# Attention products with v: two key tiles in one block every second slot, and a new placement of the surrounding units

## What was changed

The products with v run in odd slots only, two key tiles to a block of 16 recorded matmuls, after place A. Place C goes; the units have new slots in A and E. The linear layer's products no longer go through `shared` in two units but all into `scores[1]`, emptied by VectorE in one go; its transposed input (`xqT`) is copied by VectorE in one instruction instead of by ScalarE in two. Rotation, casts, rests and the stack loads have other slots, the layer-norm sums of the next batch lie in two slots instead of one, and ScalarE copies `y_acc` later in the slot.

```diff
-LOAD_X, LN1_STATS, LN1_APPLY = -37, -34, -27
-ROPE_Q, ROPE_K = -20, -17
-TAKE_PART = ((-17, -14), (-13, -12))
-REST = ((-15, -13), (-12, -12))
-STACK = ((-14, -13), (-12, -11), (-10, -10))
+LOAD_X, LN1_FIRST, LN1_SECOND, LN1_APPLY = -38, -34, -33, -27
+ROPE_Q, ROPE_K = -22, -19
+TAKE_PART = ((-18, -17), (-15, -14))
+REST = ((-17, -16), (-15, -14))
+STACK = ((-16, -15), (-14, -13), (-13, -12))
...
-SCALE_Y = 27
+SCALE_Y = 29
...
-    [("xT", 0, -24, A), ("xT", 1, -24, E)]
-    + [("q", n, -21 + n // 2, (A, E)[n % 2]) for n in range(4)]
-    + [("k", n, -19 + n, E) for n in range(4)]
-    + [("v", n, -12 + n, E) for n in range(3)] + [("v", 3, -9, A)]
+    [("xT", 0, -26, E), ("xT", 1, -25, E)]
+    + [("q", n, *at) for n, at in enumerate(((-24, A), (-24, E), (-23, E), (-22, A)))]
+    + [("k", n, *at) for n, at in enumerate(((-21, E), (-20, A), (-20, E), (-19, E)))]
+    + [("v", n, *at) for n, at in enumerate(((-13, E), (-12, A), (-12, E), (-11, E)))]
     + [("maxT", g, 4 * g - 3, A) for g in range(QUADS)]
-    + [("wo", n, *at) for n, at in enumerate(((33, E), (34, E), (35, A), (35, E)))]
-    + [("xqT", 0, 41, C)]
-    + [("ffn", 0, 42, A), ("ffn", 1, 42, E)]
+    + [("wo", n, *at) for n, at in enumerate(((32, E), (33, E), (34, A), (34, E)))]
+    + [("xqT", 0, 42, E)]
...
+def pair_of_slot(slot):
+    g, rest = divmod((slot - 4) % 16, 4)
+    return (g, rest // 2, 4 * g + 4 + rest) if rest % 2 else None
...
             def slot(s):
                 exp(s, 0)
+                exp(s, 1)
+                unit(s, A)
+                take_parts(s, 0)
+                take_parts(s, 1)
+                exp(s, 2)
                 for g in range(QUADS):
...
                         nc.scalar.copy(y_quad[:, g % 2, :], y_acc[:, :]).then_inc(y_moved, 1)
-                exp(s, 1)
-                unit(s, A)
-                take_parts(s, 0)
-                exp(s, 2)
-                unit(s, C)
-                take_parts(s, 1)
                 exp(s, 3)
-                rest_of_xqT(s)
                 unit(s, E)
...
+            def ffn(s):
+                b = batch_at(s, FFN)
+                if b is None:
+                    return
+                wait(pe, rowmax_done, rows_before(s))
+                wait(pe, shared_free, filled("xqT", 0, b))
+                wait(pe, ffn_moved, b)
+                for n in range(TT):
+                    for k in range(KT):
+                        last = nc.tensor.matmul(scores[1][:, n // 2, n % 2 * D:(n % 2 + 1) * D], xqT[:, k, n * P:(n + 1) * P],
+                                                rhs_q[:, k, :], start=(k == 0), stop=(k == KT - 1))
+                    if n % 2:
+                        last.then_inc(ffn_full, 1)
...
-                for j in range(4):
-                    h = 4 * g + j
-                    last = nc.tensor.matmul(y_acc[LANE * j:LANE * j + VW, :], v_ones[:, b % 2, kt, h, :],
-                                            probs[:, h % 8, kt, :], start=(kt == 0), stop=(kt == TT - 1))
-                if kt == TT - 1:
+                for kt in (2 * pair, 2 * pair + 1):
+                    for j in range(4):
+                        h = 4 * g + j
+                        last = nc.tensor.matmul(y_acc[LANE * j:LANE * j + VW, :], v_ones[:, b % 2, kt, h, :],
+                                                probs[:, h % 8, kt, :], start=(kt == 0), stop=(kt == TT - 1))
+                if pair == 1:
                     last.then_inc(pv_done, 1)
...
             def slot(s):
                 transposed_scores(s, 0)
                 row_scores(s, 0)
                 transposed_scores(s, 1)
-                products_with_v(s, False)
+                ffn(s)
                 unit(s, A)
+                products_with_v(s)
                 transposed_scores(s, 2)
                 row_scores(s, 1)
-                products_with_v(s, True)
-                unit(s, C)
                 transposed_scores(s, 3)
                 unit(s, E)
```

More of the change, by code:

```diff
@@ L33 @@
 ROPE_BASE = 10000.0
-LOAD_X, LN1_STATS, LN1_APPLY = -37, -34, -27
-ROPE_Q, ROPE_K = -20, -17
-TAKE_PART = ((-17, -14), (-13, -12))
-REST = ((-15, -13), (-12, -12))
-STACK = ((-14, -13), (-12, -11), (-10, -10))
+LOAD_X, LN1_FIRST, LN1_SECOND, LN1_APPLY = -38, -34, -33, -27
[3 more added lines that the diff above has]
+STACK = ((-16, -15), (-14, -13), (-13, -12))
 ROWMAX = -7
 GATHER, RECIP, PUT, SPREAD = (14, 21), (16, 24), (18, 25), (23, 26)
-SCALE_Y = 27
+SCALE_Y = 29
 PUT_MAX = -2
-LOAD_RES, ADD_BO = 28, 30
-LN2_REUSE, LN2_FIRST, LN2_SECOND, LN2_APPLY = 31, 34, 35, 36
+LOAD_RES, ADD_BO = 28, 31
+LN2_REUSE, LN2_FIRST, LN2_SECOND, LN2_APPLY = 32, 34, 35, 36
 QUANT_MAX, QUANT_ROUND = 39, 40
-FINAL_ADD, STORE = 43, 44
+FFN = 43
+FINAL_ADD, STORE = 44, 45
 AHEAD = ("xT", "q", "k", "v")
-A, C, E = range(3)
+A, E = range(2)
 UNITS = (
-    [("xT", 0, -24, A), ("xT", 1, -24, E)]
-    + [("q", n, -21 + n // 2, (A, E)[n % 2]) for n in range(4)]
-    + [("k", n, -19 + n, E) for n in range(4)]
-    + [("v", n, -12 + n, E) for n in range(3)] + [("v", 3, -9, A)]
+    [("xT", 0, -26, E), ("xT", 1, -25, E)]
+    + [("q", n, *at) for n, at in enumerate(((-24, A), (-24, E), (-23, E), (-22, A)))]
+    + [("k", n, *at) for n, at in enumerate(((-21, E), (-20, A), (-20, E), (-19, E)))]
+    + [("v", n, *at) for n, at in enumerate(((-13, E), (-12, A), (-12, E), (-11, E)))]
     + [("maxT", g, 4 * g - 3, A) for g in range(QUADS)]
-    + [("wo", n, *at) for n, at in enumerate(((33, E), (34, E), (35, A), (35, E)))]
-    + [("xqT", 0, 41, C)]
-    + [("ffn", 0, 42, A), ("ffn", 1, 42, E)]
+    + [("wo", n, *at) for n, at in enumerate(((32, E), (33, E), (34, A), (34, E)))]
+    + [("xqT", 0, 42, E)]
 )
-RHS_UNITS = [("rhs", 0, 1, E), ("rhs", 1, 3, E), ("rhs", 2, 9, C)]
+RHS_UNITS = [("rhs", 0, 2, A), ("rhs", 1, 6, A), ("rhs", 2, 10, E)]
 FIRST, END = LOAD_X + 16, 16 * (B - 1) + STORE + 1
@@ L74, in place @@
     if b == B - 1 and offset > GATHER[1] + 1:
-        offset -= 2 if offset <= SCALE_Y else 6
+        offset -= 2 if offset <= SPREAD[1] else 4 if offset == SCALE_Y else 6
     return 16 * b + offset
@@ L108, in wait, with rows_before @@
         eng.wait_ge(sem, value)
-def quad_step(slot):
-    g, kt = divmod((slot - 4) % 16, 4)
-    return g, kt, 4 * g + 4 + kt
+def pair_of_slot(slot):
+    g, rest = divmod((slot - 4) % 16, 4)
+    return (g, rest // 2, 4 * g + 4 + rest) if rest % 2 else None
+def rows_before(slot):
+    return min(2 * (slot - ROWMAX), 2 * H * B)
 def build(nc, x, wq, bq, wk, bk, wv, bv, wo, bo, rhs, cos, sin, recips, out):
@@ L224, in build @@
         ln1_done = sem("ln1_done")
+        ffn_full = sem("ffn_full")
+        ffn_moved = sem("ffn_moved")
         shared_full = sem("shared_full")
@@ L430, in slot @@
                     nc.gpsimd.tensor_scalar(xq[:, :, :], rows[:, :, :], 1.0, -ROUND, ALU.mult, ALU.add).then_inc(xq_done, 1)
[L431 to L436, removed]
                 b = batch_at(s, FINAL_ADD)
                 if b is not None:
-                    wait(pool, shared_free, filled("ffn", 1, b))
+                    wait(pool, ffn_moved, b + 1)
                     nc.gpsimd.tensor_tensor(ffn_rows(b)[:, :, :], residual(b)[:, :, :], ffn_rows(b)[:, :, :], ALU.add).then_inc(final_done, 1)
@@ L458, in slot @@
                     nc.gpsimd.tensor_tensor(second, rope[:, which, 2, :], second, ALU.add).then_inc(rope_done, 1)
+                b = batch_at(s, ADD_BO)
+                if b is not None:
+                    wait(pool, res_loaded, 16 * (b + 1))
+                    for n in range(TT):
+                        last = nc.gpsimd.tensor_tensor(residual(b)[:, n, :], residual(b)[:, n, :], bo_all[:, :], ALU.add)
+                    last.then_inc(res_bias, 1)
             for s in range(FIRST, END):
@@ L517, in unit @@
                 found = UNIT_AT.get((s, pos))
-                if found is None or found[0] not in ("xT", "q", "k", "maxT", "xqT"):
+                if found is None or found[0] not in ("xT", "q", "k", "maxT"):
                     return
@@ L535, in unit @@
                     nc.scalar.mul(maxparts[:, 0, :], shared[0:4 * TT, 0:P], -1.0).then_inc(max_rounded, 1)
[L536 to L543, removed]
             def exp(s, kt):
@@ L689, in unit @@
                 found = UNIT_AT.get((s, pos))
-                if found is None or found[0] not in ("v", "maxT", "wo", "ffn", "rhs"):
+                if found is None or found[0] not in ("v", "maxT", "wo", "xqT", "rhs"):
                     return
@@ L714, in unit, with move_ffn @@
                     nc.vector.tensor_tensor(part, shared[:, 0:D], part, ALU.add).then_inc(shared_free, 1)
-                elif name == "ffn":
-                    for u in range(2):
+                elif name == "xqT":
+                    nc.vector.tensor_copy(xqT[:, :, :], shared[:, :].bitcast(BF16).rearrange("p (k t) -> p k t", k=KT)).then_inc(shared_free, 1)
+            def move_ffn(s):
+                b = batch_at(s, FFN)
+                if b is not None:
```

(55 more changed lines are left out.)

## What the kernel has to compute

```python
x = x + attention(layernorm(x))            # q, k, v projections with biases, rotation of q and k,
                                           # softmax(q k^T / 4) v per head, output projection wo
f = layernorm(x)
s = max(abs(f), axis=-1) / 127; r = max(abs(rhs), axis=0) / 127
x = x + (round(f / s) @ round(rhs / r)) * s * r
```

## The kernel as it stood

| | |
|---|---|
| median of three runs | 1145.11 us (1145.06 to 1147.58) |
| profiled execution | 1148.35 us, span 1146.3 us |
| TensorE busy | 1043.1 us, 91% |
| VectorE busy | 846.7 us, 74% |
| ScalarE busy | 761.7 us, 66% |
| GpSimd busy | 612.6 us, 53% |
| DMA moved | 97.07 MB |
| granted TensorE clock | 0.964 of full, mean |

### Its profile

One profiled execution on the slowest core, in us unless ns is written; L12 is line 12 of the kernel. 1 busy time (PEld: TensorE's weight loads), 2 busy tenths in 40 slices (PEclk: granted clock), 3 DMA queues, 4 the chain that ended last, 5 costly groups with the idle time before them and its releaser, 6 DMA issues.

```text
span 1146.3 us, 16323 instructions
## 1 busy us (share of the span) xinstructions
PE 1043.1 (91%) x5562; PEld 438.8 (38%) x5562; DVE 846.7 (74%) x1162; ACT 761.7 (66%) x1465; POOL 612.6 (53%) x663
## 2 busy tenths in 40 slices
PE   5469999999999999999999999999999999999732
PEld 2133434444444444444444444444444444423211
DVE  5597777778778787778778787778778787788232
ACT  1147777777676777777676777777676777777600
POOL 2262444756475765756475765756474765621243
PEclk9589999999999999999999999999999999999965
DMA  4312042432424243433324243433324241420220
GB/s 117 123 56 65 21 132 57 126 80 89 108 60 107 58 124 75 125 82 92 105 62 105 58 124 75 124 80 94 105 60 108 56 125 57 125 63 21 57 65 18
DMA packets 95427, 97.07 MB, mean 85 GB/s; under 512 B 15602, under 2 KB 90994, under 8 KB 95346
## 3 DMA queue, kind: packets, MB, share of 16 engines
q1 hardware_dynamic: 92034, 93.16, 29.7%
q10 hardware_dynamic: 3312, 2.89, 0.8%
HBM read 27.27 MB, written 8.91 MB: 32 GB/s over the span
## 4 chain that ended last, share of the span: by engine, by line
PE 75%; DVE 11%; ACT 5%; issue 4%; DMA 2%; POOL 2%; SPq 1%; POOLq 0%; ACTq 0%; DVEq 0%
PE y_acc L950 19%; PE scoresT L917 17%; PE scores L932 15%; PE shared L901 12%; PE shared L892 8%; DVE rowmax L734 5%; ACT probs L554 3%; DVE f_amax L799 2%; DVE f L717 1%; PE shared L858 1%; PE shared L885 1%; SPq L272 1%; ACT xqT L538 1%; DVE y_recip L787 1%; DMA q_stack<-parts 1%
## 5 line engine op out<-in xcount | busy, mean ns | idle before, releaser
L734 DVE TENSOR_REDUCE rowmax<-scores 128x2 f32<-128x1024 f32 x512 | 618.4, 1218 | 152.2 <-PE scores L932 150.2
L554 ACT ACTIVATE probs<-scoresT 128x512 f32<-128x512 f32 x1024 | 598.1, 601 | 176.7 <-PE scoresT L917 163.1
L917 PE MATMUL scoresT<-q_stack,k_stack 98*128 98x512 bf16 x1024 | 387.7, 383 | 17.5 <-ACT probs L554 13.3
L932 PE MATMUL scores<-k_stack,q_stack 96*128 96x512 bf16 x1024 | 308.9, 383 | 10.6 <-DVE rowmax L734 7.4
L950 PE MATMUL y_acc<-probs,v_ones 128*17 128x512 f32 x2048 | 269.5, 598 | 1.7 <-ACT y_quad L580 1.7
L917 PEld LDWEIGHTS scoresT<-q_stack,k_stack 98*128 98x128 bf16 x1024 | 97.8, 97 | 234.6 <-ACT probs L554 170.0
L932 PEld LDWEIGHTS scores<-k_stack,q_stack 96*128 96x128 bf16 x1024 | 100.6, 99 | 109.0 <-DVE rowmax L734 12.8
L530 ACT ACTIVATE qk<-shared,bqk 128x256 f32<-128x256 f32 x120 | 57.2, 477 | 59.6 <-PE shared L892 59.6
L441 POOL TENSOR_TENSOR f<-x,f 128x1024 f32<-128x1024 f32 x15 | 35.8, 2390 | 112.0 <-DVE f L717 112.0
L414 POOL TENSOR_TENSOR parts<-qk,parts 128x1024 bf16<-128x1024 f32 x30 | 63.9, 2131 | 58.6 <-ACT parts L568 58.6
L454 POOL TENSOR_TENSOR parts<-qk,sin_sb 128x512 f32<-128x512 f32 x30 | 38.5, 1283 | 97.1 <-ACT qk L530 97.1
(11 more groups left out here) (104 smaller groups left out, 915.7 us busy)
## 6 DMA issues: line engine op xcount, KB each, us to landing
q_stack<-parts SPq DMA_DIRECT2D x192, 128.0 KB
k_stack<-parts SPq DMA_DIRECT2D x186, 128.0 KB
xn<-in_L_attn_x_dram SPq DMA_DIRECT2D x16, 512.0 KB, 7.9
y_raw<-y_quad SPq DMA_DIRECT2D x128, 64.0 KB
yT<-recips SPq DMA_DIRECT2D x32, 256.0 KB
x<-in_L_attn_x_dram SPq DMA_DIRECT2D x15, 512.0 KB, 4.1
out_dram<-f SPq DMA_DIRECT2D x15, 512.0 KB, 5.1
q_stack<-maxparts SPq DMA_DIRECT2D x128, 4.0 KB, 1.7
```

The costliest lines, as they stand in the source:

```text
L554: nc.scalar.activation(probs[:, h % 8, kt, :], scoresT[kt % 2][:, :], ACT.Exp, scale=SCALE).then_inc(exp_done, 1)
L734: nc.vector.tensor_reduce(rowmax[:, g % 2, col:col + 2], scores[pair][:, :, :], AX.X, ALU.max).then_inc(rowmax_done, 1)
L917: nc.tensor.matmul(scoresT[kt % 2][:, :], k_stack[:, b % 2, h, kt * P:(kt + 1) * P], q_stack[:, b % 2, h, :], start=True, stop=True).then_ ...
L932: last = nc.tensor.matmul(scores[pair][:, u, :], q_stack[0:ROWS, b % 2, h, qt * P:(qt + 1) * P], k_stack[0:ROWS, b % 2, h, :], start=True, ...
```

## Forecast, written ahead of the run

TensorE, busy for 91% of the span, was taken to set the pace. From 1145.1 us, 27 saved and 6 charged gave about 1124, and some wait relief 1122 us, range 1104 to 1138.

## On the chip

Run time went up by 1.9%.

The changed kernel takes 1168.05 us (1165.72 to 1169.8, four runs) against 1145.09 us before: a ratio of 1.0194, 95% interval 1.0182 to 1.0206. It is slower by 23 us where 23 us less was forecast.

The account below looks back on a forecast made before the run.

Parts of the forecast that it names:

- The saving of the pairing: Products with v: two key tiles in one block pay about 0.21 us once, 128 entries fewer, about 27 us saved.
- a term taken off TensorE reaches the end unless the new order starves it: TensorE, busy 91% of the span: work taken off it in every batch should shorten the kernel, unless starved.
- the charge for starving TensorE in the even slots: Even slots lose 0.99 us of TensorE work, ScalarE keeps four exponentials; about 0.4 us net in 15 batches, 6 us.
- the two score banks and the odd slot behind hide most of the difference: Slot 14, TensorE 1.76 us against ScalarE 3.64 us: two score banks and lag into the odd slot hide part.
- remove little streaming; they move waits: Half-bank units, the FFN's move into a score bank and other rotation slots: little streaming removed, waits moved; no size given.
- some of the waits of before go: Some waits of the kernel before disappear; some wait relief takes the forecast from about 1124 to 1122 us.
- With fill and drain unchanged: Start and end of the kernel: assumed unchanged beside the 6 us charge for even slots.
- The strongest way to the other side: Two-bank coupling absorbs nothing: slot 14 and three other even slots cost 47 us against 27 saved, 1165 us; slower 0.08.

## Looking back

### Why the prediction was wrong

The forecast was 23 us less than before, and the kernel took 23 us more. The main cause of the loss is that the new order starves TensorE of more than the change takes off it. Take the distances from one start to the next in TensorE's records: its stream, the sum of the shortest usual ones, fell by 2.0 us in each of the twelve steady batches, and the gaps, what the distances are longer, rose by 3.27 us, from 2.37 to 5.64. Most of the gaps lie at two places that the new placement made. The first casts of q and k moved from slots 15 and 2 of a batch into slots 14 and 15, the k casts ahead of a rotation that had not ended (2.79 us of gaps a batch, none there before), and the linear layer's products moved into a bank that row maxima still held (1.01 us, 0.11 before). With the casts moved on into slots 15, 1, 3 and 5 the kernel took 1154.09 us, with the maxima made ahead of the `xqT` copy as well 1144.57 us, against 1168.05 us changed and 1145.09 us before.

Each half of the change is slow by itself. The pairing alone, put into the kernel before, took 1163.88 us, with its added gaps in other slots. The new placement alone, with one key tile in every slot, took 1186.68 us, some 16 us of it lost to a lower clock (an estimate: ten batches took 68.0 us where two without a fall of the clock took 66.4). So the two places explain the gaps of the kernel with both halves; they do not make the pairing harmless in any order.

- The saving of the pairing, put at 0.21 us a block and 27 us in all: near right. Two single steps took 2.14 us with their entries, the block takes 1.93 us, and the busy time of the products with v fell from 269.5 to 248.0 us. The Trainium skill's page TensorEngine Tiling (Array Packing), Key Properties, says that a change of tiling mode drains the engine. The trace fits this in that each entry that is left out brings about 0.2 us; no run here tells the drain from the rest of that time.
- That a term taken off TensorE reaches the end unless the new order starves it: the saving did leave the stream, and the condition decided the outcome. In the kernel before with only the pairing added the stream was 1.55 us less a batch and the gaps 2.64 us more, 1.87 us of these in even slots.
- The failed step is the charge for starving TensorE in the even slots, "about 0.4 us net in 15 batches, 6 us" against 27 us saved. The gaps rose by 3.27 us a batch in the steady part, eight times as much. Slot 14 had been seen, with 1.76 us of TensorE work against 3.64 us of ScalarE work, and the prediction let the two score banks and the odd slot behind hide most of the difference of 1.88 us; 1.50 us of gap stayed in slot 14. Another 1.29 us in slot 15 were not in the sum: the casts of k waited 24.9 us in all for GpSimd's rotation (6.3 us before), a chain of four operations that ends 5.75 us after the last k unit is emptied. The same 24.9 us, and 2.56 us of gaps in slots 14 and 15, appear when the products with v are made one key tile a slot: a cost of the places, without any pairing. Taking that wait away is not enough, though: with the casts behind the fourth exponential it fell to 4.1 us, the gaps moved on into slots 0 and 1, and the time was 1163.3 us.
- That the moved units, rotation and linear layer "remove little streaming; they move waits", and that some of the waits of before go: new ones came, and they were larger. The linear layer's products in `scores[1]` waited for maxima, 13.6 us in all, and with the maxima made earlier the time fell by 6.1 us. Two v units in one slot without products with v left 0.74 us of gap in slot 4 (0.20 before).
- "With fill and drain unchanged" missed too. From slot 6 of batch 14 on no projections are left to make, most even slots hold only scores, and the last two batches grew by 2.9 and 5.2 us; filling up to the first batch and draining behind the last gave back 3.8 us. The last batch takes 53.1 us before the change and 53.1 us with the new places and one key tile in every slot, 55.6 us with the pairing alone and 58.3 us with both: there the new places cost only together with the pairing.
- The strongest way to the other side, 1165 us with 3.1 us a batch lost to starving, came within about 3 us of the result and near the 3.27 us measured, but partly by luck: it had slot 14 lose 1.9 us and three other even slots 0.4 us each, where slots 15 and 11 are among the three largest. It was given a chance of 0.08 for all that is slower.

What stays open: why gaps of 4.20 us a batch remain with both edits. 1.33 us of them lie in slot 1, where the trace shows VectorE late with the first output-projection unit; whether another place for that would bring the kernel under the one before by the full 2 us a batch was not tried.

### What to carry to other kernels

A saving on the bottleneck engine counts only if every slot still gives it as much work as the others need in that slot: make the table of work by slot and engine for the new order, and follow each moved operation back to the end of what it reads, with durations, before crediting the sum. An operation that waits on its engine ahead of the one that feeds the bottleneck hands its wait on (here 1.54 us of ScalarE, then 1.14 us of TensorE); put it where the bottleneck has a long block of its own work. Measure gaps from start to start, since busy time can rise while work falls (by 3.7 us with the pairing alone).

### What the runs showed of the hardware that was not expected

GpSimd's product with the sine table that waits for the last unit of q or k (line 460 of the changed kernel) took 1.27 us in 17 records, all 15 of q and two of k, and 1.85 us in the other 13 of k. These 13 are the ones that ran beside VectorE's product `yT` (line 800), which had begun 0.50 us earlier and overlapped them for 0.72 us in the median. In the kernel before, it is a product of q with the cosine table (line 451) that took 1.85 us beside `yT` in 12 records, and the same product of k took 1.29 us in the median. Once there GpSimd's began first, by 0.11 us: it took 1.27 us, and `yT` 2.24 us instead of 1.22. So the scaling of y in its new slot lengthens the rotation that the k casts wait for by 0.58 us, where before it lengthened that of q. The Trainium skill's page SBUF — State Buffer, section SBUF: two separate sides, says that GpSimd and a VectorE operation with two SBUF inputs take turns at a shared pair of ports, the one that starts second waiting; the trace agrees in kind.

With one key tile in every slot and the new places, the granted clock fell to half for a short stretch in ten of the twelve steady batches, and such a batch took about 68.0 us, one without it 66.4 us. Stretches of that run (busy us and records of TensorE, its weight loads, VectorE, ScalarE and GpSimd; granted clock; share and GB/s of DMA):

```profile
462.00:468.80 6.80, 4.57 (x27) 1.36 (x24) 5.95 (x12) 5.15 (x11) 6.72 (x6) 1.00 0.31 62
468.80:472.20 3.40, 3.36 (x20) 1.25 (x19) 2.81 (x3) 2.56 (x5) 3.40 (x5) 1.00 0.52 162
528.40:535.20 6.80, 4.57 (x27) 1.34 (x24) 5.97 (x12) 5.15 (x11) 6.72 (x6) 1.00 0.31 61
535.20:538.60 3.40, 3.40 (x14) 0.60 (x12) 2.41 (x3) 2.02 (x4) 3.40 (x5) 0.51 0.53 166
```

The same slots with the same 4.57 us of TensorE busy in 6.8 us, a wait of 1.98 us among them, were followed by the full 2.4 GHz in one batch and by half of it, 1.2 GHz, in the next. In the changed kernel the clock was 1.00 from 90 to 1019 us, so it has no part in the result's steady pace.
